# New orders of work on four engines of a two-layer graph attention kernel

**Profile.** How to read it: one execution, slowest core, us unless ns; L and a number is a source line. 1 busy time by engine, 2 the same in 40 slices (tenths; PEclk the granted TensorE clock), 3 DMA queues, 4 the chain that set the end, 5 groups by cost and what they waited for, 6 DMA issues and landing times.

```text
span 167.0 us, 4126 instructions; the slowest of 8 cores (162.5 to 167.0 us)
## 1 busy us (share of the span) xinstructions
PE 139.9 (84%) x1264; PEld 122.3 (73%) x1264; DVE 115.2 (69%) x269; ACT 99.1 (59%) x292; POOL 85.3 (51%) x117
## 2 busy tenths in 40 slices
PE   5939994899999889889999998998999997797200
PEld 5939993898998678687878897797878874565100
DVE  0454214027658935987688879697798999989981
ACT  3466582489983469548556885656715864661450
POOL 5202200993304586750195388842688867275641
PEclk9999999789999999999999999999999999999855
DMA  4999998000000000000000000100010001010112
GB/s 137 222 307 292 312 324 289 28 0 4 2 0 4 0 0 2 4 0 0 4 0 2 4 2 0 47 4 0 0 53 2 2 4 47 0 53 0 47 47 94
DMA packets 4196, 9.77 MB, mean 58 GB/s; under 512 B 592, under 2 KB 2128, under 8 KB 4176
## 3 DMA queue, kind: packets, MB, share of 16 engines
q1 hardware_dynamic: 4176, 9.52, 18.4%
HBM read 7.95 MB, written 1.57 MB: 57 GB/s over the span
## 4 chain that ended last, share of the span: by engine, by line
PE 38%; DVE 22%; issue 14%; DMA 12%; POOL 5%; ACT 4%; SPq 2%; DVEq 1%; POOLq 0%; ACTq 0%
PE p_bank L481 24%; DMA xT_in<-xt 7%; DVE weights L1012 5%; DMA w_stage<-wts 5%; PE context L553 2%; DVE sum L1072 2%; PE t_bank L622 2%; POOL prod L1167 2%; DVE wlog L984 2%; PE scores L529 2%; PE t_bank L539 2%; DVE stats L1077 2%; DVE sd_shift L901 1%; PE t_bank L572 1%; PE context L639 1%
## 5 line engine op out<-in xcount | busy, mean ns | idle before, releaser
L481 PE MATMUL p_bank<-xT,w_q 128*128 128x256 f32 x108 | 16.5, 300 | 5.9 <-ACT qT L705 5.6
L481 PEld LDWEIGHTS p_bank<-xT,w_q 128*128 128x128 f32 x108 | 14.6, 200 | 6.7 <-issue 6.5
L723 ACT ACTIVATE probs<-masked,neg_max 128x128 f32<-128x128 f32 x48 | 18.5, 396 | 0.0
L1167 POOL TENSOR_TENSOR prod<-th,const 128x768 f32<-128x768 f32 x8 | 14.8, 1846 | 6.7 <-ACT th L766 6.6
L391 POOL TENSOR_TENSOR xT<-xT_in,xT 128x384 fp32r<-128x384 f32 x6 | 6.0, 1010 | 21.2 <-ACT xT L683 21.1
L1189 POOL TENSOR_TENSOR w_rows<-qwT,own_head 96x512 fp32r<-96x512 f32 x8 | 8.7, 1091 | 14.1 <-ACT qwT L827 14.1
L481 PE MATMUL p_bank<-xT,w_k 128*128 128x256 f32 x108 | 15.9, 294 | 0.0
L1153 POOL TENSOR_TENSOR probs<-probs,rden 128x768 f32<-128x768 f32 x8 | 11.7, 1468 | 8.2 <-DVE rden L944 8.2
L1012 DVE SCALAR_TENSOR_TENSOR weights<-t_bank,pqw,clip 128x128 f32<-128x128 f32 x48 | 13.3, 342 | 3.2 <-PE t_bank L622 2.9
L481 PE MATMUL p_bank<-w_h,x1T 128*128 128x384 f32 x72 | 14.6, 346 | 1.0 <-DVE x1T L871 1.0
L481 PEld LDWEIGHTS p_bank<-xT,w_k 128*128 128x128 f32 x108 | 14.4, 198 | 0.4 <-issue 0.2
(11 more groups left out here) (116 smaller groups left out, 345.9 us busy)
## 6 DMA issues: line engine op xcount, KB each, us to landing
xT_in<-xt SPq DMA_DIRECT2D x4, 384.0 KB, 10.5
x_res<-xn SPq DMA_DIRECT2D x4, 384.0 KB, 11.7
y<-x_res SPq DMA_DIRECT2D x8, 192.0 KB, 1.9
weights<-wqk SPq DMA_DIRECT2D x3, 384.0 KB, 5.8
w_stage<-wts SPq DMA_DIRECT2D x2, 576.0 KB, 9.9
weights<-wts SPq DMA_DIRECT2D x2, 576.0 KB, 8.2
const<-cst SPq DMA_DIRECT2D x1, 592.0 KB, 8.6
mix<-bv SPq DMA_DIRECT2D x1, 192.0 KB, 7.6
```

Source lines behind the costliest of these rows:

```text
L481: last = te.matmul(dst, left(a, kt), right(b, kt), start=(kt + n == 0 and not begun), stop=(kt == KT - 1 and n == 2))
L723: last = act.activation(probs0[:, k % 2, b, j * P:(j + 1) * P], masked[:, k % 2, n, :], ACT.Exp, bias=neg_max[:, k % 2, n:n + 1], accum_ou ...
L1167: pool.tensor_tensor(prod[:, :, :, 0:HD1], th[:].rearrange("p (h e) -> p h e", h=H1).unsqueeze(1).broadcast_to([P, 2, H1, HD1]), w_sd.rear ...
```

**Starting point.**

| what | value |
|---|---|
| median time, and its 3 runs | 167.25 us (167.0 to 167.45) |
| span of the profiled execution | 167.0 us, cores 162.5 to 167.0 us |
| TensorE matmuls busy | 139.9 us (84%), 1264 |
| VectorE busy | 115.2 us (69%), 269 |
| ScalarE busy | 99.1 us (59%), 292 |
| GpSimd busy | 85.3 us (51%), 117 |
| chain that ended last | PE 38%, DVE 22%, issue 14%, DMA 12%, POOL 5%, ACT 4% |

**Reference program.**

```python
def layer0(x, Wq, bq, Wk, bk, Wv, bv, Wf, bf, mask):      # _L0_gnn_ref: 6 heads of 64
    q, k, v = heads(x @ Wq + bq), heads(x @ Wk + bk), heads(x @ Wv + bv)
    scores = einsum('bhqd,bhkd->bhqk', q, k) / sqrt(64)
    probs = softmax(scores + where(mask, 0.0, -9e15)[:, None], axis=-1)
    ctx = einsum('bhqk,bhkd->bhqd', probs, v)
    return join_heads(ctx) @ Wf + bf

def layer1(x, adj, W, b, w_src, w_dst, H_w, H_b):          # _L1_gnn_ref: 12 heads of 32
    h = einsum('bnd,ade->bane', x, W)
    th = tanh(h)
    attn = einsum('bane,aeo->bano', th, w_src) + swapaxes(einsum('bane,aeo->bano', th, w_dst), 2, 3)
    attn = where(attn >= 0, attn, 0.2 * attn)
    attn = softmax(where(~adj[:, None], -999.0, attn), axis=-1)
    f = elu(join_heads(einsum('banm,bame->bane', attn, h) + b))
    gate = sigmoid(x @ H_w.T + H_b)
    return gate * f + (1.0 - gate) * x

x = layernorm(x + layer0(x, ..., adj))     # x: 64 x 128 x 384 float32, adj: 64 x 128 x 128 bool
x = layernorm(x + layer1(x, adj, ...))
```

**Modification.** Only the table of orders changes. Each engine has the same stages as before, in another order. On TensorE ten of the twelve `warm` stages leave the start: one stands behind `qk` 5, nine stand from `wb` 18 on. `v` 2 and 3, `s` 2, `pT` 0 and 1 and `pv0` 0 stand ahead of `qk` 12. `gate` 6 and 7 stand near the end. The lists of the other three engines are cut to their beginnings and ends.

```diff
--- before.py
+++ after.py
@@ -62,83 +62,83 @@
 
 ORDERS = {
     "PE": [
-        ("warm", 0), ("warm", 1), ("warm", 2), ("warm", 3), ("warm", 4), ("warm", 5), ("warm", 6), ("warm", 7),
-        ("warm", 8), ("warm", 9), ("warm", 10), ("warm", 11), ("qk", 0), ("qk", 1), ("qk", 2), ("qk", 3), ("qk", 4),
-        ("qk", 5), ("v", 0), ("s", 0), ("qk", 6), ("qk", 7), ("v", 1), ("qk", 8), ("s", 1), ("qk", 9), ("qk", 10),
-        ("qk", 11), ("qk", 12), ("qk", 13), ("s", 2), ("pT", 0), ("pT", 1), ("qk", 14), ("s", 3), ("v", 2),
-        ("pv0", 0), ("qk", 15), ("pT", 2), ("pT", 3), ("qk", 16), ("qk", 17), ("pv0", 1), ("pT", 4), ("f", 0),
-        ("f", 1), ("pT", 5), ("s", 4), ("v", 3), ("pv0", 2), ("x1T", 0), ("s", 5), ("v", 4), ("h", 0), ("x1T", 1),
-        ("f", 2), ("pT", 6), ("qk", 18), ("pT", 7), ("qk", 19), ("h", 1), ("pv0", 3), ("pT", 8), ("qk", 20),
-        ("qwT", 0), ("qk", 21), ("pT", 9), ("qk", 22), ("qk", 23), ("wb", 0), ("wb", 1), ("v", 5), ("wb", 2),
-        ("pv0", 4), ("s", 6), ("gate", 0), ("qwT", 1), ("x1T", 2), ("s", 7), ("f", 3), ("wb", 3), ("wb", 4), ("h", 2),
-        ("wb", 5), ("pv1", 0), ("pT", 10), ("pT", 11), ("f", 4), ("pv0", 5), ("sumsT", 0), ("pv1", 1), ("gate", 1),
-        ("sumsT", 1), ("pT", 12), ("f", 5), ("pT", 13), ("qwT", 2), ("v", 6), ("x1T", 3), ("gate", 2), ("wb", 6),
-        ("x1T", 4), ("h", 3), ("wb", 7), ("pv0", 6), ("wb", 8), ("h", 4), ("pT", 14), ("pT", 15), ("v", 7),
-        ("pv1", 2), ("pv0", 7), ("qwT", 3), ("sumsT", 2), ("gate", 3), ("wb", 9), ("x1T", 5), ("f", 6), ("qwT", 4),
-        ("f", 7), ("wb", 10), ("h", 5), ("wb", 11), ("wb", 12), ("gate", 4), ("x1T", 6), ("wb", 13), ("pv1", 3),
-        ("h", 6), ("sumsT", 3), ("wb", 14), ("qwT", 5), ("gate", 5), ("x1T", 7), ("pv1", 4), ("wb", 15), ("wb", 16),
-        ("h", 7), ("wb", 17), ("qwT", 6), ("sumsT", 4), ("pv1", 5), ("wb", 18), ("wb", 19), ("gate", 6), ("sumsT", 5),
-        ("qwT", 7), ("wb", 20), ("gate", 7), ("wb", 21), ("wb", 22), ("pv1", 6), ("wb", 23), ("sumsT", 6), ("pv1", 7),
-        ("sumsT", 7),
+        ("warm", 0), ("warm", 1), ("qk", 0), ("qk", 1), ("qk", 2), ("qk", 3), ("qk", 4), ("qk", 5), ("warm", 2),
+        ("s", 0), ("v", 0), ("qk", 6), ("qk", 7), ("qk", 8), ("qk", 9), ("qk", 10), ("s", 1), ("qk", 11), ("v", 1),
+        ("v", 2), ("pT", 0), ("pT", 1), ("v", 3), ("s", 2), ("pv0", 0), ("qk", 12), ("qk", 13), ("f", 0), ("s", 3),
+        ("qk", 14), ("pT", 2), ("pT", 3), ("qk", 15), ("qk", 16), ("x1T", 0), ("qk", 17), ("pv0", 1), ("s", 4),
+        ("v", 4), ("h", 0), ("f", 1), ("pT", 4), ("pT", 5), ("qk", 18), ("qk", 19), ("qk", 20), ("pT", 6), ("s", 5),
+        ("pv0", 2), ("v", 5), ("x1T", 1), ("qk", 21), ("qk", 22), ("qk", 23), ("f", 2), ("qwT", 0), ("h", 1),
+        ("pT", 7), ("wb", 0), ("s", 6), ("pv0", 3), ("wb", 1), ("pT", 8), ("gate", 0), ("pT", 9), ("wb", 2), ("s", 7),
+        ("pv0", 4), ("pv1", 0), ("pT", 10), ("f", 3), ("sumsT", 0), ("qwT", 1), ("gate", 1), ("pT", 11), ("x1T", 2),
+        ("v", 6), ("x1T", 3), ("h", 2), ("wb", 3), ("pv0", 5), ("wb", 4), ("wb", 5), ("f", 4), ("h", 3), ("f", 5),
+        ("pT", 12), ("qwT", 2), ("gate", 2), ("x1T", 4), ("pT", 13), ("pv1", 1), ("pv0", 6), ("wb", 6), ("sumsT", 1),
+        ("h", 4), ("wb", 7), ("wb", 8), ("v", 7), ("qwT", 3), ("gate", 3), ("pT", 14), ("x1T", 5), ("f", 6),
+        ("pT", 15), ("pv1", 2), ("wb", 9), ("pv0", 7), ("sumsT", 2), ("h", 5), ("wb", 10), ("wb", 11), ("f", 7),
+        ("gate", 4), ("qwT", 4), ("x1T", 6), ("pv1", 3), ("wb", 12), ("wb", 13), ("qwT", 5), ("sumsT", 3), ("h", 6),
+        ("wb", 14), ("wb", 15), ("x1T", 7), ("gate", 5), ("wb", 16), ("wb", 17), ("pv1", 4), ("h", 7), ("sumsT", 4),
+        ("qwT", 6), ("pv1", 5), ("sumsT", 5), ("wb", 18), ("warm", 3), ("wb", 19), ("warm", 4), ("qwT", 7),
+        ("warm", 5), ("wb", 20), ("warm", 6), ("wb", 21), ("wb", 22), ("pv1", 6), ("wb", 23), ("sumsT", 6),
+        ("warm", 7), ("warm", 8), ("pv1", 7), ("gate", 6), ("sumsT", 7), ("gate", 7), ("warm", 9), ("warm", 10),
+        ("warm", 11),
     ],
     "ACT": [
-        ("xhi", 0), ("xhi", 1), ("whi", 0), ("whi", 1), ("whi", 2), ("whi", 3), ("whi", 4), ("whi", 5), ("qkout", 0),
-        ("qkout", 1), ("whi", 6), ("qkout", 2), ("qkout", 3), ("xhi", 2), ("qkout", 4), ("qkout", 5), ("xhi", 3),
-        ("neg", 0), ("vout", 0), ("neg", 1), ("qkout", 6), ("qkout", 7), ("exp", 0), ("vout", 1), ("xhi", 4),
-        ("xhi", 5), ("qkout", 8), ("qkout", 9), ("qkout", 10), ("qkout", 11), ("exp", 1), ("qkout", 12),
...
-        ("elu", 3), ("x1hi", 7), ("pqw", 6), ("qwhi", 6), ("out", 2), ("sumsTo", 4), ("hout", 7), ("qwTo", 6),
-        ("gatet", 5), ("elu", 4), ("sumsTo", 5), ("pqw", 7), ("qwhi", 7), ("hcopy", 7), ("qwTo", 7), ("out", 3),
-        ("gatet", 6), ("elu", 5), ("sumsTo", 6), ("sumsTo", 7), ("elu", 6), ("out", 4), ("elu", 7), ("out", 5),
-        ("gatet", 7), ("out", 6),
+        ("xhi", 0), ("xhi", 1), ("whi", 0), ("whi", 1), ("whi", 2), ("qkout", 0), ("whi", 3), ("qkout", 1),
+        ("whi", 4), ("qkout", 2), ("whi", 5), ("qkout", 3), ("whi", 6), ("qkout", 4), ("qkout", 5), ("xhi", 2),
+        ("xhi", 3), ("whi", 7), ("vout", 0), ("qkout", 6), ("qkout", 7), ("neg", 0), ("qkout", 8), ("qkout", 9),
+        ("whi", 8), ("qkout", 10), ("exp", 0), ("qkout", 11), ("xhi", 4), ("vout", 1), ("xhi", 5), ("exp", 1),
...
+        ("hcopy", 6), ("elu", 3), ("x1hi", 7), ("pqw", 6), ("qwhi", 6), ("sumsTo", 4), ("hout", 7), ("out", 2),
+        ("qwTo", 6), ("hcopy", 7), ("sumsTo", 5), ("elu", 4), ("pqw", 7), ("qwhi", 7), ("qwTo", 7), ("elu", 5),
+        ("gatet", 5), ("out", 3), ("sumsTo", 6), ("sumsTo", 7), ("elu", 6), ("gatet", 6), ("out", 4), ("elu", 7),
+        ("out", 5), ("gatet", 7), ("out", 6),
     ],
     "DVE": [
-        ("xlo", 0), ("xlo", 1), ("wlo", 0), ("wlo", 1), ("wlo", 2), ("wlo", 3), ("v_rows", 0), ("wlo", 4), ("wlo", 5),
-        ("wlo", 6), ("mask", 0), ("max", 0), ("mask", 1), ("max", 1), ("rden0", 0), ("rden0", 1), ("mask", 2),
-        ("max", 2), ("mask", 3), ("wlo", 7), ("wlo", 8), ("clo", 0), ("rden0", 2), ("max", 3), ("wlo", 9), ("clo", 1),
-        ("sum0", 0), ("sum0", 1), ("stats0", 0), ("rden0", 3), ("mv0", 0), ("mask", 4), ("consts", 0), ("stats0", 1),
...
-        ("sum1", 4), ("e", 22), ("e", 23), ("stats1", 4), ("mixa", 5), ("rden1", 6), ("mv1", 4), ("mixb", 5),
-        ("f_raw", 6), ("sum1", 5), ("ex", 6), ("stats1", 5), ("mixa", 6), ("rden1", 7), ("mv1", 5), ("mixb", 6),
-        ("f_raw", 7), ("sum1", 6), ("ex", 7), ("stats1", 6), ("mixa", 7), ("mv1", 6), ("mixb", 7), ("sum1", 7),
-        ("stats1", 7), ("mv1", 7), ("out", 7),
+        ("xlo", 0), ("xlo", 1), ("wlo", 0), ("wlo", 1), ("wlo", 2), ("wlo", 3), ("wlo", 4), ("wlo", 5), ("v_rows", 0),
+        ("wlo", 6), ("mask", 0), ("max", 0), ("wlo", 7), ("rden0", 0), ("mask", 1), ("max", 1), ("wlo", 8),
+        ("rden0", 1), ("gate_rows", 0), ("clo", 0), ("mask", 2), ("max", 2), ("sum0", 0), ("stats0", 0), ("mv0", 0),
+        ("mask", 3), ("max", 3), ("rden0", 2), ("consts", 0), ("x1lo", 0), ("mask", 4), ("clo", 1), ("max", 4),
...
+        ("mixb", 4), ("e", 21), ("sum1", 4), ("e", 22), ("e", 23), ("stats1", 4), ("mixa", 5), ("rden1", 6),
+        ("mixb", 5), ("mv1", 4), ("f_raw", 6), ("sum1", 5), ("ex", 6), ("stats1", 5), ("mixa", 6), ("mv1", 5),
+        ("rden1", 7), ("mixb", 6), ("f_raw", 7), ("sum1", 6), ("ex", 7), ("stats1", 6), ("mixa", 7), ("mixb", 7),
+        ("mv1", 6), ("sum1", 7), ("stats1", 7), ("mv1", 7), ("out", 7),
     ],
     "POOL": [
-        ("heads", 0), ("xlo", 2), ("xlo", 3), ("xlo", 4), ("xlo", 5), ("norm", 0), ("x_res", 0), ("x_res", 1),
-        ("x_res", 2), ("norm", 1), ("norm", 2), ("rstd0", 0), ("norm", 3), ("x_res", 3), ("rstd0", 1), ("clip", 0),
-        ("clip", 1), ("xlo", 6), ("xlo", 7), ("prod", 0), ("norm", 4), ("prod", 1), ("rstd0", 2), ("rows", 0),
...
-        ("hb", 4), ("hb", 5), ("rstd0", 7), ("prod", 6), ("rows", 5), ("ex", 3), ("rstd1", 2), ("prod", 7),
-        ("rows", 6), ("ex", 4), ("rstd1", 3), ("rows", 7), ("hb", 6), ("ex", 5), ("hb", 7), ("rstd1", 4),
+        ("heads", 0), ("xlo", 2), ("xlo", 3), ("norm", 0), ("xlo", 4), ("x_res", 0), ("xlo", 5), ("norm", 1),
+        ("clip", 0), ("xlo", 6), ("rstd0", 0), ("x_res", 1), ("xlo", 7), ("norm", 2), ("clip", 1), ("x_res", 2),
+        ("prod", 0), ("norm", 3), ("hb", 0), ("rstd0", 1), ("rows", 0), ("norm", 4), ("x_res", 3), ("norm", 5),
...
+        ("rows", 4), ("hb", 5), ("rstd0", 7), ("rows", 5), ("prod", 6), ("ex", 3), ("rstd1", 2), ("prod", 7),
+        ("rows", 6), ("ex", 4), ("hb", 6), ("rows", 7), ("rstd1", 3), ("ex", 5), ("hb", 7), ("rstd1", 4),
     ],
```

More of the change, by code:

```diff
@@ L83 @@
     ],
     "ACT": [
-        ("xhi", 0), ("xhi", 1), ("whi", 0), ("whi", 1), ("whi", 2), ("whi", 3), ("whi", 4), ("whi", 5), ("qkout", 0),
-        ("qkout", 1), ("whi", 6), ("qkout", 2), ("qkout", 3), ("xhi", 2), ("qkout", 4), ("qkout", 5), ("xhi", 3),
```

(29 more changed lines are left out.)

**Outcome.** Change in run time: +1.7%.

The changed kernel took 170.53 us (median of 5 runs, 169.87 to 172.48) against 167.45 us before in the same session; the ratio is 1.0168, with a 95% interval of 1.0135 to 1.0201. It is slower by 1.7%, about 2.8 us.

What follows compares the result with a forecast made beforehand. Loads were taken to bound the kernel to about 30 us, then a TensorE that hardly rests, with VectorE full towards the end. (3.0 + 1.5 + 0.5 - 1.5) x 2/3, about 2.4, plus 0.4 us gave 164.4 us, range 161.2 to 168.0.

Steps and rivals of the forecast that it cites:

- The late gates leave the path to the last weight products: Tail of TensorE: two gate projections leave the path to the last weight products; only 0.5 us counted, VectorE being the limit.
- Products in the tail, whose clock is 0.96: Tail of TensorE: warm-up products placed there, where the clock is 0.96, were to gain 0.4 us more.
- The pause ahead of the thirteenth projection is filled: TensorE, thirteenth q/k projection: work needing no new load covers the 2.96 us pause, gain 3.0 us; avoided low clock, some 1.5.
- A third of the lead is lost on the way: After the start: fixed orders on four engines and a nearly full VectorE take a third off the summed gain.
- Without the warm-up real projections run slowly: Start of TensorE: with ten of twelve warm-up products gone, real projections run slowly, costing 1 to 2 us.
- The strongest way to the other side: TensorE slow through most of 12 to 26 us, an engine waiting in the second half: 169 us; chance of slower 0.23.

**Why the prediction was wrong.**

The changed orders took 170.5 us against 167.5 (ratio 1.0168), where 164.4 us and a gain were forecast. **The main cause is the move of the last two gate projections behind the last value product.** With these two put back into the pauses of TensorE (and the tanh that frees a bank for them put earlier on ScalarE) and nothing else changed, the kernel took 167.26 us against 167.24 before, a ratio of 1.0013 (0.9976 to 1.0049). The other way round, the kernel before with only its two last gates (and one tanh) moved late took 169.53 us, a ratio of 1.0151. Nearly all of this is TensorE's clock:

- **The clock.** Before, the two gates, some 2 us each, kept TensorE dense between 142 and 149 us. Without them it stood 2.03 and 1.42 us, its granted clock fell to 0.5 (1.2 GHz), and the value product of graph 7 took 2.8 us where it took 1.5. Sixteen more idle products in the two pauses, with the gates left late, brought the time to 168.39 us (ratio 1.0076). This is 1.5 us of the 2.8, and at the least, since the filler held the clock all the way only on four of eight cores. On those four the time from the start of graph 5's value product to that of the last sum on VectorE was 23.1 to 23.3 us, the same as on most cores with the gates back in the pauses (23.1 to 23.2 on six of eight); on the three cores whose last value product still ran slow it was 24.5 to 24.6, and in the changed kernel 26.1 to 26.4 on six cores.
- **The place.** VectorE needs the gate of graph 6 before it can go on to the last output. On cores whose clock stayed up the late gate cost little: from the last value product to the last sum it was 8.2 us with the gate late and 8.1 with it early (8.4 and 8.0 in the old orders). Putting the last transposes of sums ahead of that gate made it dear: 9.5 us on such cores and 171.49 us in all, with VectorE waiting 2.00 us for the gate's tanh on the slowest core.

The Trainium skill, "TensorE: Matmul & The Clock Gate", section "What's actually happening", says that the throttled state is the default and that activity releases it. The trace agrees at both ends of the kernel: the first real projections at 2.26 and 2.12 us behind 5.18 us without work, and the tail at half speed.

The forecast's own sum, (3.0 + 1.5 + 0.5 - 1.5) x 2/3 + 0.4, is 2.7 us, so 164.5 us. Step by step:

- *The late gates leave the path to the last weight products and gain 0.5 us.* This is the step that failed. They were not in the way: they stood in pauses in which TensorE waits for VectorE. The move took the work out of the pauses, the clock fell, and the last value product and all that waits for it came later. The sign was wrong, and the size is the whole result.
- *Products in the tail, whose clock is 0.96, gain 0.4 us.* Wrong. The clock there was 0.96 because of the gates; between 150 and 158 us it is now 0.60 on the slowest core. The nine small products are spread too thinly to hold it: without them the kernel took 169.59 us, no slower than with them, with the same clock on the slowest core and one that had come back by the last value product on the seven others.
- *The pause ahead of the thirteenth projection is filled, 3.0 us, and the low clock behind it goes, 1.5 us.* On TensorE this happened: the pause went from 2.96 to 0.55 us and the projection behind it from 1.95 to 1.24 us. But the gain was mis-sized. The pause of 2.96 us and the low clock behind it were those of the slowest core of one execution; on the other seven the pause was 0 to 1.02 us. By graph 5's value product, ahead of which both kernels have done the same work but for the warm-up, TensorE's lead was 1.5 us (medians of the cores, 135.4 against 136.9).
- *A third of the lead is lost on the way.* Mis-sized: all of it is. Even with the gates in the pauses, the last sum on VectorE starts at 159.3 us (medians of the cores) where it started at 158.4 before. Two things eat the lead. The new orders bring a fall of the clock at 125 us, behind pauses of 0.60 and 0.86 us: with the gates in the pauses, the second-layer projection there took 3.0 to 3.2 us on five cores, all the slowest ones, and 1.8 on three; the last sum starts at 159.7 us on the five and at 158.1 on the three (medians). And VectorE is slower later on: between its sums of graphs 3 and 4 it took 11.27 us (core 5) where it took 9.06 (core 0 of the kernel before). Of these 2.2 us, 1.05 are the one sum that lasted 1.97 us instead of 0.92, 0.62 a small subtraction that lasted 0.79 instead of 0.17, and about 0.5 an output product that stood elsewhere. Why those two lasted longer no run isolates, and no run took work off VectorE.
- *Without the warm-up real projections run slowly, 1 to 2 us.* Right: 2.26 and 2.12 us where they took 1.32 and 1.24, 1.8 us together.
- *The strongest way to the other side, 169 us: TensorE stays slow from 12 to 26 us, and some engine waits for a late partner in the second half.* The direction and nearly the size were right and half of the reason. The clock fell, but at the other end: from about 15 us on the projections of the start took 1.24 us on the slowest core.

**What to carry to other kernels.**

Work of TensorE that seems to be in the way near the end may be what keeps its clock up for the thin products around it. Before moving a dense block, look at the pauses that it fills; a few idle products between thin ones don't replace it. Read a pause on all cores before counting it as a gain, measure a lead where both orders have done the same work, and here, where VectorE was busy 18.48 of 20 us, count it from VectorE's rows. When two changes differ in time, compare cores with a like clock: that told the clock from the place of the gates, which the times alone did not.

**What had not been expected.**

The clock fell after pauses of 2.03 and 1.42 us with TensorE busy in between, and on some cores of one execution it came back some microseconds sooner than on others; core 3 ended at 164.1 us, core 1 at 168.3 us, with the same program. A similar fall stands at 125 us, behind two short pauses of GpSimd's and VectorE's making. The pauses are the same on all eight cores (0.60 and 0.86 or 0.87 us), and the clock fell on four of them.

Busy time of VectorE isn't all work. It grew from 115.2 to 117.7 us with the same 269 instructions. One sum of 128 x 384 that takes 0.55 us alone lasted from 136.88 to 138.81 in the changed kernel, while GpSimd made its products (timelines of the two engines, core 1):

```profile
136.88 1.93 DVE L1072 SCALAR_TENSOR_TENSOR sum<-mix,x_res 128x384 f32<-128x384 f32 x1
...
136.46 1.93 POOL L1167 TENSOR_TENSOR prod<-th,const 128x768 f32<-128x768 f32 x1 [1.53 <-ACT th L766]
```

The sum ended 0.4 us after the product did, as if it had been held until then. The Trainium skill, "Advanced Engine Details and Errata", section "VectorE Performance Modes", says that the second SBUF port of VectorE is shared with GpSimd, so that GpSimd instructions and VectorE instructions in a two-port mode block each other. The rows show the two side by side; whether this sum is such an instruction they don't show, and no run here isolates it.
